# History attention pooling in the perceiver kernel: chunks 32 to 39 in two softmax groups of four, and another order at the stage's end

### Which function is being tuned?

```python
eh = _gelu(_ln(historical_data @ hist_W + hist_b, hist_ln_g, hist_ln_b))   # 12544 x 512
aw = _gelu(eh @ ctx_W1 + ctx_b1) @ ctx_W2 + ctx_b2                          # 12544 x 1
aw = jax.nn.softmax(aw, axis=1)
cc = jnp.sum(eh * aw, axis=1)                                               # 512
kp = _gelu(_ln(cc @ kg_W1 + kg_b1, kg_ln_g, kg_ln_b)) @ kg_W2 + kg_b2
```

### What was edited?

Chunks 32 to 39 become two groups of four instead of one group of eight. ScalarE makes weights in slots 15, 23, 31, 39, 43 and 47 instead of 15, 23, 31, 39 and 47. VectorE does two pieces of group 3 in each of the slots 40 to 43, the four pieces of the new group 4 in slots 44 to 47, and the first piece of group 5 in slot 48: 37 pieces in the loop instead of 33, and 11 large and 4 small ones behind it instead of 15 large and 4 small. The number of pieces stays 52. Behind the loop ScalarE makes the weights of chunks 40 to 43 before the Gelus of the last chunk, and the last chunk's keys and values are turned and split earlier.

```diff
--- before.py
+++ after.py
@@ -45,9 +45,10 @@
 GC = 8
 GP = GC // 2
 GW = GC * CH
-GROUPS = [(8 * g, 8 * g + 8) for g in range(5)] + [(40, 44), (44, 48), (48, 49)]
+GROUPS = [(8 * g, 8 * g + 8) for g in range(4)] + [(4 * g, 4 * g + 4) for g in range(8, 12)] + [(48, 49)]
 NGR = len(GROUPS)
-STEADY = 5
+STEADY = 6
+VISITS = {15: 0, 23: 1, 31: 2, 39: 3, 43: 4, 47: 5}
 FRONT_SLOT = 12
 C2 = 512
 CT = C2 // P
@@ -742,12 +743,12 @@
             mean_square(NCH - 1)
             weight_hidden(NP - 3, 0)
             spread_rstd(NCH - 1)
+            values_turn(NCH - 1)
             weight_hidden(NP - 3, 1)
             weight_logit(NP - 4)
             weight_hidden(NP - 2, 0)
             weight_hidden(NP - 2, 1)
             weight_logit(NP - 3)
-            values_turn(NCH - 1)
             weight_hidden(NP - 1, 0)
             weight_hidden(NP - 1, 1)
             weight_logit(NP - 2)
@@ -1269,10 +1270,6 @@
             high_part(0)
             high_part(1)
 
-            def group_before(n):
-                group = (n - GC - 7) // GC
-                return group if (n - GC - 7) % GC == 0 and 0 <= group < STEADY else None
-
             def feature_pair(n):
                 i, second = divmod(n - 3, 2)
                 if 0 <= i < NP:
@@ -1282,8 +1279,8 @@
             for n in range(NCH):
                 if n % 2 == 1 and 0 <= (n - 7) // 2:
                     hide_act((n - 7) // 2)
-                one_past, two_past = (group_before(n - past) is not None for past in (1, 2))
-                if 1 <= n and group_before(n - 2) is None and group_before(n - 3) is None:
+                one_past, two_past = (VISITS.get(n - past) is not None for past in (1, 2))
+                if 1 <= n and VISITS.get(n - 2) is None and VISITS.get(n - 3) is None:
                     keys_full(n - 1)
                 if two_past:
                     values_copy(n - 1)
@@ -1303,23 +1300,22 @@
                 squares(n, 1)
                 if one_past:
                     feature_pair(n - 1)
-                if n + 1 < NCH and (one_past or two_past):
+                if one_past or two_past:
                     keys_full(n)
-                if group_before(n) is not None:
-                    weights(group_before(n))
+                if VISITS.get(n) is not None:
+                    weights(VISITS.get(n))
                 else:
                     feature_pair(n)
             widen(NCH - 1)
             hide_act(NP - 4)
             feature_pair(NCH)
             feature_pair(NCH + 1)
+            values_copy(NCH - 1)
             hide_act(NP - 3)
+            weights(STEADY)
             feature_pair(NCH + 2)
             feature_pair(NCH + 3)
-            keys_full(NCH - 1)
             hide_act(NP - 2)
-            values_copy(NCH - 1)
-            weights(STEADY)
             hide_act(NP - 1)
             weights(STEADY + 1)
             weights(STEADY + 2)
@@ -1581,7 +1577,7 @@
                 dve.wait_ge(h_w2, i + 1)
                 if i % GP == 0 and i >= 2 * GP:
                     dve.wait_ge(h_ws, pieces_before((i // GP - 1) * GC))
-                    dve.wait_ge(h_gm, i // GP - 1)
+                    dve.wait_ge(h_gm, sum(hi <= (i // GP - 1) * GC for lo, hi in GROUPS))
                 V.tensor_scalar(logits[:, gb, at:at + width], bank[:, 6, 0:width], v_hist["b2"], None, ALU.add,
                                 ALU.max, accum_out=pair_max[:, gb, i % GP:i % GP + 1]).then_inc(h_lg, 1)
                 if i == pairs_of(group)[-1]:
@@ -1596,6 +1592,15 @@
                 part_of = eh[:, gb, c, lo:lo + width]
                 V.tensor_tensor_reduce(part_of, part_of, logits[:, gb, lo:lo + width], 1.0, 0.0, ALU.mult, ALU.add,
                                        group_stats[:, group, half * CT + c:half * CT + c + 1]).then_inc(h_ws, 1)
+
+            def sums_in(n):
+
+                group, piece = divmod(n - 2 * GC, GC)
+                if group < 3:
+                    return [(group, piece)] if group >= 0 else []
+                if n < 5 * GC + 4:
+                    return [(3, 2 * piece), (3, 2 * piece + 1)]
+                return [(4, piece - 4)] if n < 6 * GC else [(5, 0)]
 
             def mask_rows():
                 dve.wait_ge(ld_mask, 16)
@@ -1621,9 +1626,10 @@
                     variance(n - 1)
                 if n % 2 == 0 and 0 <= (n - 8) // 2:
                     logit((n - 8) // 2)
-                group, piece = divmod(n - 2 * GC, GC)
-                if 0 <= group:
+                sums = sums_in(n)
+                if sums:
                     dve.wait_ge(h_rs, n)
+                for group, piece in sums:
                     weighted_sum(group, *pieces_of(group)[piece])
                 if 0 <= n - 1:
                     normalise(n - 1, 0)
@@ -1636,24 +1642,20 @@
                     spread_x("var1")
                 if n == FRONT_SLOT + 3:
                     spread_x("xn1")
-            left = [(STEADY - 1, p) for p in pieces_of(STEADY - 1)[NCH - 2 * GC - GC * (STEADY - 1):]]
+            left = pieces_of(STEADY - 1)[1:]
             variance(NCH - 1)
-            weighted_sum(left[0][0], *left[0][1])
+            weighted_sum(STEADY - 1, *left[0])
             normalise(NCH - 1, 0)
             normalise(NCH - 1, 1)
+            keys_parts(NCH - 1)
             logit(NP - 4)
-            for group, p in left[1:5]:
-                weighted_sum(group, *p)
+            for p in left[1:]:
+                weighted_sum(STEADY - 1, *p)
             logit(NP - 3)
-            for group, p in left[5:]:
-                weighted_sum(group, *p)
+            for p in pieces_of(STEADY):
+                weighted_sum(STEADY, *p)
             logit(NP - 2)
-            keys_parts(NCH - 1)
-            for p in pieces_of(STEADY)[0:2]:
-                weighted_sum(STEADY, *p)
             logit(NP - 1)
-            for p in pieces_of(STEADY)[2:]:
-                weighted_sum(STEADY, *p)
             gs = group_stats
             dve.wait_ge(h_gm, NGR)
             link(V.tensor_reduce(g_max[:, :], gs[:, :, MAX_COL], AX_X, ALU.min))
```

### What did one profiled run look like?

One profiled execution on the slowest core, in us unless ns is written; L12 is line 12 of the kernel. 1 busy time (PEld: TensorE's weight loads), 2 busy tenths in 40 slices (PEclk: granted clock), 3 DMA queues, 4 the chain that ended last, 5 costly groups with the idle time before them and its releaser, 6 DMA issues. The chain is left out here.

```text
span 895.9 us, 21679 instructions
## 1 busy us (share of the span) xinstructions
PE 843.2 (94%) x8828; PEld 683.6 (76%) x8828; DVE 631.3 (70%) x1289; ACT 549.8 (61%) x952; POOL 104.1 (12%) x116
## 2 busy tenths in 40 slices
PE   3999999999999999987989989999999999999988
PEld 3988888888888888856786963677777777778776
DVE  2655657777777777689963449999999999992253
ACT  1777778688697787783821110367777767778521
POOL 1232222222222222210000000000000000000000
PEclk9999999999999999998979999999999999999988
DMA  3476576567657756618608969969888798715100
GB/s 130 142 201 201 160 219 158 175 173 220 183 177 191 197 167 178 178 37 183 267 1 118 164 128 159 212 134 205 189 182 217 162 198 212 149 75 189 51 1 7
DMA packets 93004, 140.85 MB, mean 157 GB/s; under 512 B 8036, under 2 KB 83302, under 8 KB 92072
## 3 DMA queue, kind: packets, MB, share of 16 engines
q1 hardware_dynamic: 92904, 139.45, 61.5%
HBM read 87.07 MB, written 52.36 MB: 156 GB/s over the span
## 5 line engine op out<-in xcount | busy, mean ns | idle before, releaser
L1416 ACT ACTIVATE prob<-bank 128x1024 f32<-128x1024 f32 (+1 forms) x200 | 191.0, 1005 | 73.8 <-PE bank L1012 73.0
L1908 DVE TENSOR_REDUCE unit_max<-bank 128x1 f32<-128x512 f32 (+1 forms) x350 | 221.3, 676 | 18.4 <-PE bank L988 16.6
L648 PE MATMUL bank<-hc_high,w_high 128*128 128x256 f32 x392 | 115.9, 296 | 8.6 <-POOL hc_low L1476 8.4
L1573 DVE SCALAR_TENSOR_TENSOR normed<-bank,b_centered,rstd_wide 128x256 f32<-128x256 f32 x196 | 85.5, 478 | 48.2 <-ACT rstd_wide L1241 48.2
L1012 PEld LDWEIGHTS bank<-q_stack,k_stack 64*128 64x128 f32 x1568 | 102.6, 187 | 12.5 <-issue 3.8
L648 PE MATMUL bank<-hc_high,w_low 128*128 128x256 f32 x392 | 111.3, 284 | 0.0
L648 PE MATMUL bank<-hc_low,w_high 128*128 128x256 f32 x392 | 111.0, 283 | 0.0
L1012 PE MATMUL bank<-q_stack,k_stack 64*128 64x128 f32 x1568 | 103.0, 268 | 3.7 <-issue 1.5
L1027 PE MATMUL bank<-prob,vals 128*32 128x128 f32 x3136 | 106.4, 276 | 0.0
L988 PE MATMUL bank<-k_stack,q_max 64*128 64x512 f32 (+1 forms) x400 | 98.8, 489 | 2.8 <-DVE unit_max L1908 2.7
L1234 ACT ACTIVATE square<-bank,b_centered 128x256 f32<-128x256 f32 x196 | 81.6, 473 | 26.4 <-PE bank L648 26.4
(11 more groups left out here) (326 smaller groups left out, 1329.9 us busy)
## 6 DMA issues: line engine op xcount, KB each, us to landing
k_stack<-k_scratch SPq DMA_DIRECT2D x112, 336.0 KB, 6.5
k_scratch<-k_high SPq DMA_DIRECT2D x98, 256.0 KB, 3.6
vals<-v_scratch SPq DMA_DIRECT2D x8, 1666.0 KB, 9.5
v_scratch<-vst SPq DMA_DIRECT2D x12, 1088.0 KB, 9.7
hc_raw<-in_ctx_t SPq DMA_DIRECT2D x49, 256.0 KB, 3.1
k_scratch<-k_low SPq DMA_DIRECT2D x49, 256.0 KB, 3.5
w_ffn<-in_l SPq DMA_DIRECT2D x4, 1920.0 KB, 14.6
w_l<-in_l SPq DMA_DIRECT2D x6, 603.0 KB, 5.7
```

What stands on the lines that cost most here:

```text
L648: last = nc.tensor.matmul(out_ap, lhs, rhs, start=(n == 0), stop=(n == len(pairs) - 1))
L1416: A(prob[:, e % NPB, :, 0:width], bank[:, at:at + 2, 0:width], ACT.Exp).then_inc(c_exp, 1)
L1573: V.scalar_tensor_tensor(out=normed[:, n // 2 % 2, c, at:at + CH], in0=bank[:, 2 * b + half, (c % 2) * CH:(c % 2 + 1) * CH], scalar=b_cent ...
L1908: V.tensor_reduce(unit_max[:, s % 2, u, hh:hh + 1], bank[:, at[hh], 0:width], AX_X, ALU.max, negate=True).then_inc(c_red, 1)
```

### How long did it take before?

| | before |
|---|---|
| median of 3 runs | 900.52 us (898.42 to 900.85) |
| profiled execution | 897.66 us |
| its span | 895.9 us |
| PE busy | 843.2 us (94%) |
| DVE busy | 631.3 us (70%) |
| ACT busy | 549.8 us (61%) |
| POOL busy | 104.1 us (12%) |
| `weighted_sum` pieces (L1597) | 52, from 136.0 to 414.9 us of the span |
| next stage starts on `cc_wide` | 416.65 us (L648 on PE) |

### What happened to the run time?

About level: a run takes 0.48% less time than it did.

The changed kernel took 896.42 us (median of 20 runs, 891.97 to 903.40), the kernel before beside it 900.47 us (20 runs, 895.75 to 904.50). The ratio is 0.9952, 95% interval 0.9933 to 0.9972: 4.3 us faster, between 2.5 and 6.0 (the medians differ by 4.05 us).

What follows compares the result with a forecast made beforehand. TensorE was taken to set the loop's pace, unchanged, and VectorE the stage's end; 2.3 us from sums and some 0.4 from maximum and shift make 2.7 us saved, giving 897.7 us, 8 times in 10 between 896.0 and 900.3.

Steps and rivals of the forecast that it cites:

- The sum for the end: Behind the loop: 2.3 us from VectorE's large sums plus some 0.4 us from maximum and shift, 2.7 us saved.
- their 4.6 us: Behind the loop: what taking four large sums away would save if VectorE alone counted, 4.6 us.
- the maximum over the groups: Behind the loop on VectorE: maximum and shift over the groups, some 0.4 us, fall into idle time.
- The loop "unchanged": In the loop: TensorE sets the pace, VectorE has room, so a second sum per slot leaves the loop's length unchanged.
- the forecast had 0.8: In the loop slot shown: a second sum delays the normalisation by about 0.8 us, within 2.5 us of room.
- the forecast's way to a slower kernel: Slots 40 to 43: GpSimd's low parts run against sums; TensorE waiting over 1 us in each gives about 903 us.
- Everything later moves with it: Behind the stage's end: everything later moves with the 2.7 us saved at the end.

### Why was the prediction right in direction and too small in size?

**The main cause.** The gain of about 4 us has two halves. The first is the stage's end: the four sums that were moved into the loop, together with the new order behind it (ScalarE makes the weights of chunks 40 to 43 earlier, VectorE sums them ahead of the last logits), let VectorE finish the stage 2.45 us earlier. From the last variance of the loop to TensorE's first product on the pooled vector it took 29.20 us before and 26.74 us after, the same to 0.01 us in a second pair of traces; the loop itself became 0.4 us longer. The second half is the stage behind, whose program was not changed: up to the reciprocal of the first attention's sums it took 51.57 and 51.63 us before and 49.07 and 49.61 us after, because VectorE waited less there (1.93 and 2.44 us instead of 4.41) for a TensorE whose clock was low for a shorter time. That the earlier end is what shortened the low clock is not shown.

For the first half the traces show that both parts are needed. Loop (from the variance of slot 39 on) and end together took 104.82 us before; with the sums moved and the old order 104.74 us, with the new order and the old groups 105.62 us, with both 102.75 us. The times are less clear: with the sums moved and the old order the kernel was 2.3 us faster (0.5 to 4.3), which its trace does not explain. When three additions delayed the stage's end of the changed kernel, the end took 30.32 us, the stage behind 53.48 us, and the whole gain was gone (ratio 1.0002, 0.9973 to 1.0032).

**The sum for the end: right, with some luck.** It was forecast that four sums less would not be worth their 4.6 us, since ScalarE's two table loads and the extra Exp come in front of the last chunk's Gelus; that the Exp of chunks 44 to 47 would come about 0.5 us later; that four large sums would be left where there had been six; and that the maximum over the groups would fall into idle time: 2.7 us. Counted from the last variance, that Exp starts after 17.33 us instead of 16.84, and four sums were left at 405.76 us where six had been at 405.91. The end gained 2.45 us. (900.52 less 2.7 is 897.8; 897.7 was written.) The luck is in TensorE's clock, of which the forecast says nothing: in both traces of the changed kernel it stayed at 1.00 from 400 to 404 us, and the last chunk's products took 2.11 us. In the run with the delay, whose program is the same up to there, the clock was 0.60, the products took 3.64 us and that Exp started after 18.86 us. Without the 2.14 us of its additions that end would be about 28.2 us, an estimate from this one trace, and the gain 1.0 us.

**The loop "unchanged": off by 0.4 us.** A second sum was expected to cost VectorE only slack. But the low parts on GpSimd wait for a count of finished sums, which kept them out of the sums' way; with two sums a slot the count runs ahead and GpSimd starts first. Timeline of the changed kernel, slots 42 and 43:

```profile
340.18 0.36 PE L649 MATMUL bank<-hc_high,w_high 128*128 128x256 f32 x1 [0.24 <-DVE normed L1569]
...
343.73 1.27 POOL L1472 TENSOR_TENSOR hc_low<-hc_raw,hc_high 128x512 fp32r<-128x512 f32 x1
343.80 2.28 DVE L1593 CUSTOM_DVE_ANT_0 eh<-eh,logits 128x1024 f32<-128x1024 f32 x1 [0.80 <-POOL h_rstd L1477]
...
347.16 0.87 DVE L1569 SCALAR_TENSOR_TENSOR normed<-bank,b_centered,rstd_wide 128x256 f32<-128x256 f32 x2
```

And of the kernel before, where the low part comes behind the sum:

```profile
343.68 1.23 DVE L1597 CUSTOM_DVE_ANT_0 eh<-eh,logits 128x1024 f32<-128x1024 f32 x1 [0.80 <-POOL h_rstd L1481]
...
345.05 1.28 POOL L1476 TENSOR_TENSOR hc_low<-hc_raw,hc_high 128x512 fp32r<-128x512 f32 x1 [1.41 <-DVE group_stats L1597]
345.33 0.88 DVE L1573 SCALAR_TENSOR_TENSOR normed<-bank,b_centered,rstd_wide 128x256 f32<-128x256 f32 x2 [0.42 <-ACT rstd_wide L1241]
```

A sum that starts 0.07 us behind the low part takes 2.28 us instead of 1.23; five of the 52 sums took 2.28 to 2.34 us. In slots 41 to 43 the normalisation (`normed`) starts 4.3 us behind the slot's variance instead of 2.6: 1.7 us later, where the forecast had 0.8. TensorE waits for it only once, 0.24 us in slot 42; where the rest of the 0.4 us arises was not found. All four traces of kernels with the new groups have a loop of 76.01 to 76.14 us, all four with the old ones 75.62 or 75.63. This was the forecast's way to a slower kernel; the mechanism was there, the price was 0.4 us and not over 1 us in each of four slots. The Trainium skill says in "SBUF — State Buffer", section "SBUF: two separate sides", that a VectorE operation with two SBUF inputs and a GpSimd operation that reads SBUF share a port pair as an exclusive lock, held for a whole instruction by whichever starts first; the trace agrees, with 2.28 us against 1.23.

**"Everything later moves with it": the step that failed.** The forecast took the rest of the kernel as unchanged in length. The stage behind did not merely move, it became 2.0 to 2.5 us shorter in both pairs of traces, and this is the larger part of what the forecast missed. Its program is the same, but TensorE's granted clock is not. Windows of TensorE (window, us, PE busy, PEclk, DMA share, GB/s), kernel before, first and second trace:

```profile
452.00:470.00 18.00, 16.39 (x96) 0.72 0.00 0
```

```profile
452.00:470.00 18.00, 16.39 (x97) 0.72 0.00 0
```

Changed kernel, first and second trace:

```profile
452.00:470.00 18.00, 16.08 (x110) 0.91 0.36 46
```

```profile
452.00:470.00 18.00, 16.87 (x114) 0.87 0.35 46
```

What the clock costs there is read from the timelines: one wait of VectorE for TensorE is where the traces part. Kernel before, first trace (L760 are matmuls that only keep TensorE busy, L838 the turning of probabilities that VectorE waits for):

```profile
461.25 4.97 PE L760 MATMUL bank<-const 128*128 128x128 f32 x28
...
466.06 0.49 PE L838 MATMUL bank<-const,conv 128*128 128x128 f32 x3
...
466.66 0.56 DVE L1775 COPY probT<-bank 128x384 f32<-128x384 f32 x1 [4.41 <-PE bank L838]
```

Changed kernel, first trace:

```profile
455.86 5.00 PE L761 MATMUL bank<-const 128*128 128x128 f32 x28
...
461.29 0.56 DVE L1777 COPY probT<-bank 128x384 f32<-128x384 f32 x1 [1.93 <-PE bank L839]
```

And its second trace:

```profile
457.70 3.37 PE L761 MATMUL bank<-const 128*128 128x128 f32 x28
...
460.91 0.49 PE L839 MATMUL bank<-const,conv 128*128 128x128 f32 x3
...
461.51 0.56 DVE L1777 COPY probT<-bank 128x384 f32<-128x384 f32 x1 [2.44 <-PE bank L839]
```

VectorE waits 4.41 us in the kernel before (4.41 in its second trace too) and 1.93 and 2.44 us in the changed one; the differences, 2.5 and 2.0 us, are the whole difference of the stage. The 28 filler matmuls stand in program order ahead of the three that matter, so the wait depends on when TensorE comes to them and on how long they take. In the kernel before, the clock was at its lower level (1.2 of 2.4 GHz) from 454 to 465 us; TensorE began the fillers 1.0 us before VectorE was ready to wait, and they took 4.97 us. In the second trace of the changed kernel it began them 1.4 us before, and at full clock they took 3.37 us. In the first trace they took 5.00 us, since the clock fell on them, but up to 456 us it had been full and TensorE began them 3.5 us before. Together: 2.45 less 0.4, and 2.0 to 2.5 from the stage behind, make 4.05 to 4.55 us, against 4.3 measured (2.5 to 6.0).

**What stays open.** What moves the fall of the clock. In every trace the granted clock fell to 0.50 in the first attention: from 454 to 465 and from 453 to 464 us in the two traces of the kernel before, from 456 to 460 and from 449 to 457 us in those of the changed one. Two traces of each kernel and the clock of whole executions (median 0.986 against 0.980) show that the shorter fall came with the changed kernel; which part of the change brings it is not shown. With the sums moved and the old order it was as before (VectorE waited 4.39 us). In the kernel before the clock also fell at the stage's end (0.53 from 403 to 406 us), in the changed one it stayed at 1.00 from 388 to 417 us, in both traces. Filling TensorE's idle time at the stage's end of the kernel before moved that fall from the window of 404 to 412 us to the one of 412 to 420 us; VectorE's wait in the attention became 2.64 us, but the stage as a whole only 0.7 us shorter, and the time no shorter. So a link between the two falls is neither shown nor excluded. What lies behind the first attention took 427.7 and 431.2 us in the two traces of the kernel before and 431.9 and 427.5 us in those of the changed one, so no part of the gain is put there.

### What carries over to other kernels?

Moving work out of the tail of a stage is worth only what the next chain in line allows: list what the freed engine would do next and what feeds it, and move the feeder in the same change. Where one engine is paced by a count of another's finished pieces, doing those pieces earlier removes the pacing; check what then runs side by side. Matmuls that only keep TensorE busy are not free where they stand ahead of a product that somebody waits for: their length at the lower clock belongs into the sum, and so does how late TensorE comes to them.

### What did the runs show of the hardware?

A stretch of idling did not decide by itself whether TensorE's clock fell. Behind 2.46 us without a matmul before 403.03 us the granted clock of the kernel before was 0.53 (403 to 406 us); behind 2.57 us before 399.52 us it stayed at 1.00 in the changed kernel; behind the same 2.57 us before 399.87 us in the run with the delay it was 0.60 (400 to 404 us), in a program that is the same up to there. Of the four traces with the new order at the stage's end the clock held at this place in two and fell in two (0.58 in the kernel before with that order alone).

A table load on ScalarE took 1.28 us; it started 0.02 us behind the end of the Gelu ahead of it, and the Exp behind it started 1.29 us after the load's start (394.53 and 395.82 us). The Trainium skill gives in "ScalarE: Activation LUTs", section "What ACT_TABLE_LOAD costs", about 1283 ns for the load and as an addition a drain of about 1380 ns, 2.66 us for a switch. The load agrees; the addition does not show in this case.
